# Residual sums formed in the attention stage, and loaded doubly buffered by the MLP stage

### What does this kernel compute?

```python
h  = einsum('bhid,oi,od->bho', x, weighted_sum, weight)     # token mixing
x0 = layernorm(h)                                           # no gain, no shift
n  = ln(x0, g1, beta1)
q, k, v = phi((n @ wq), proj), phi((n @ wk), proj), n @ wv  # 16 heads of 64
attn = causal_linear_attention(q, k, v) @ wo
x1 = x0 + attn
h  = h + x1 + (gelu(ln(x1, g2, beta2) @ w1 + b1) @ w2 + b2) # residual and MLP
h  = h + routed_ffn(layernorm(h))   # one shared expert, 8 routed experts, top 4, capacity
```

### Which lines change?

The attention stage keeps `h` and `x0` in four buffers each. VectorE, which scaled the projection out of PSUM into `at`, now adds it to `x0` in place. ScalarE adds `b2` to `h` in place, and GpSimd adds the new `x0` to that, in place too. Two arrays are stored where three were, both later than before. The MLP stage loads the two sums, each into two buffers, and uses them as they come; its two additions on GpSimd, and the one on ScalarE, are gone.

```diff
+AHEAD = 4
-        hT = sb("hT", [DT, HALF])
+        hT = sb("hT", [AHEAD, DT, HALF])
-        x0 = sb("x0", [DT, HALF])
+        x0 = sb("x0", [AHEAD, DT, HALF])
-        at = sb("at", [DT, HALF])
+        def place(u):
+            return (2 * u[0] + u[1]) % AHEAD
...
                 elif what[0] == "p":
                     step("project_read", after(u, -1), bank)
+                    step("residual", after(u, -1))
...
-            def store_h(u): ...
-            def store_x0(u): ...
-            def store_attention(u): ...
+            def store_sums(u):
+                sp.wait_ge(x1_ready, units(u, 1, 1))
+                sp.dma_start(rows("x0_dram", u), x0[:, place(u), :, :]).then_inc(x1_stored, 16)
+                sp.wait_ge(hx_ready, units(u, 1, 1))
+                sp.dma_start(rows("h_dram", u), hT[:, place(u), :, :]).then_inc(hx_stored, 16)
...
                 if not start:
-                    store_attention(after(u, -1))
+                    store_sums(after(u, -1))
...
             def h(u):                                              # ScalarE
                 act.wait_ge(tok_done, units(u, XS, XS))
-                if some(units(u, 1, 0)):
-                    act.wait_ge(h_stored, units(u, 16, 0))
-                    act.wait_ge(xc_ready, units(u, 1, 0))
+                if some(units(u, 1, 1 - AHEAD)):
+                    act.wait_ge(hx_stored, units(u, 16, 16 * (1 - AHEAD)))
...
             def normed(u):                                         # ScalarE
...
+                act.wait_ge(xc_ready, units(u, 1, 1))
+                act.wait_ge(mean_done, units(u, 1, 1))
+                for m in range(DT):
+                    nc.scalar.activation(hT[:, place(u), m, :], hT[:, place(u), m, :], ACT.Identity,
+                                         bias=b2[:, m:m + 1]).then_inc(hb_ready, 1)
...
             def x0_rows(u):                                        # VectorE
-                if some(units(u, 1, 0)):
-                    ve.wait_ge(x0_stored, units(u, 16, 0))
-                    ve.wait_ge(tn_ready, units(u, DT, 0))
+                if some(units(u, 1, 1 - AHEAD)):
+                    ve.wait_ge(x1_stored, units(u, 16, 16 * (1 - AHEAD)))
+                    ve.wait_ge(hx_ready, units(u, 1, 1 - AHEAD))
...
             def project_read(u, bank_no):                          # VectorE
-                nc.vector.tensor_scalar(at[:, :, :], pF[bank_no]..., 1 / WO_SCALE, None,
-                                        ALU.mult).then_inc(at_ready, 1)
+                nc.vector.scalar_tensor_tensor(x0[:, place(u), :, :], pF[bank_no]..., 1 / WO_SCALE,
+                                               x0[:, place(u), :, :], ALU.mult, ALU.add).then_inc(x1_ready, 1)
...
+            def residual(u):                                       # GpSimd
+                gp.wait_ge(x1_ready, units(u, 1, 1))
+                gp.wait_ge(h_ready, units(u, 1, 1))
+                gp.wait_ge(hb_ready, units(u, DT, DT))
+                nc.gpsimd.tensor_tensor(hT[:, place(u), :, :], hT[:, place(u), :, :], x0[:, place(u), :, :],
+                                        ALU.add).then_inc(hx_ready, 1)
...
# MLP stage
-        x0b, hb_in, atb = sb("x0b", [DT, T]), sb("hb_in", [DT, T]), sb("atb", [DT, T])
-        x1, hb, hx = sb("x1", [DT, T]), sb("hb", [DT, T]), sb("hx", [DT, T])
+        x1, hx = sb("x1", [2, DT, T]), sb("hx", [2, DT, T])
+        def load_sums(sp, i):
+            for dst, name, arrived in ((x1, "x0_dram", x1_in), (hx, "h_dram", hx_in)):
+                sp.dma_start(dst[:, i % 2, :, :], io[name][i].rearrange("t p n -> p t n")).then_inc(arrived[i % 2], 16)
...
             def load(i):                                           # SyncE
-                sp.wait_ge(x1_ready, count(i, DT, 0))
-                sp.wait_ge(hb_ready, count(i, DT, 0))
-                load_rows(sp, i)
+                if i >= 2:
+                    sp.wait_ge(mean2_done, count(i, 1, -1))
+                    sp.wait_ge(xc2_ready, count(i, DT, -DT))
+                    sp.wait_ge(hx_added, count(i, 1, -1))
+                load_sums(sp, i)
...
             def mean2(i):                                          # TensorE
-                pe.wait_ge(x1_ready, count(i, DT, DT))
+                arrived(pe, x1_in, i)
...
             def w2(i, js):                                         # TensorE
-                    pe.wait_ge(hx_ready, count(i, DT, DT))
+                    arrived(pe, hx_in, i)
...
-            def residual(i):                                       # ScalarE: hb <- hb_in + b2
-            def rows(i):                                           # GpSimd: x1 <- x0b + atb
-            def sums(i):                                           # GpSimd: hx <- hb + x1
```

More of the change, by code:

```diff
@@ L113, in attention_phase @@
         b1 = sb("b1", [DT])
+        b2 = sb("b2", [DT])
         blank = sb("blank", [ROW], U32)
@@ L155, in _ @@
                     sp.dma_start(b1[:, :], io["beta1"]).then_inc(loaded, 16)
+                    sp.dma_start(b2[:, :], io["b2"]).then_inc(loaded, 16)
                     sp.wait_ge(zeroed, 1)
@@ L159, in _ @@
                     sp.dma_start(proj2[DH:P, DH:P], io["proj"]).then_inc(proj_loaded, 16)
-                    sp.wait_ge(loaded, 96)
+                    sp.wait_ge(loaded, 112)
                     sp.wait_ge(proj_loaded, 64)
@@ L194, in _ @@
                                              scale=QK_SCALE).then_inc(qk_hi, 1)
-                    act.wait_ge(loaded, 96)
+                    act.wait_ge(loaded, 112)
                     nc.scalar.activation(wv_h[:, :, :], wv_w[:, :, :], ACT.Copy, scale=V_SCALE).then_inc(vo_hi, 1)
@@ L201, in _ @@
                     ve.memset(proj2[:, :], 0.0).then_inc(zeroed, 1)
-                    ve.wait_ge(loaded, 96)
+                    ve.wait_ge(loaded, 112)
                     for k in range(XK):
@@ L266, in attention_phase @@
         x0_ready, tn_ready, nh_ready, nl_ready = sem("x0_ready"), sem("tn_ready"), sem("nh_ready"), sem("nl_ready")
-        h_stored, x0_stored = sem("h_stored"), sem("x0_stored")
         qk_done, e_ready, z_read, f_ready, fh_ready, fl_ready = (
@@ L277, in attention_phase @@
             sem("kv_done"), sem("kva_zeroed"), sem("kva_ready"), sem("kvh_ready"), sem("kvl_ready"))
-        at_done, at_ready, at_stored = sem("at_done"), sem("at_ready"), sem("at_stored")
+        at_done, hb_ready, x1_ready, x1_stored, hx_ready, hx_stored = (
+            sem("at_done"), sem("hb_ready1"), sem("x1_ready1"), sem("x1_stored"), sem("hx_ready1"), sem("hx_stored"))
         NKV = 4 * (CH - 1)
         UNITS = 2 * SEQS
+        def place(u):
+            return (2 * u[0] + u[1]) % AHEAD
         def quad_heads(q):
@@ L445, in run @@
             step("project_read", (SEQS - 1, 1), LAST_BANK)
+            step("residual", (SEQS - 1, 1))
         block = ctx.enter_context(nc.Block())
@@ L480, in unit @@
                     clear_slots(u[0])
-                if after(u, 2)[0] < SEQS:
-                    store_x0(after(u, 2))
                 if not start:
-                    store_attention(after(u, -1))
+                    store_sums(after(u, -1))
                 if after(u, 4)[0] < SEQS:
@@ L487, in unit @@
                         load(after(u, 4), k)
-                if after(u, 3)[0] < SEQS:
-                    store_h(after(u, 3))
             for u in ((0, 0), (0, 1)):
@@ L495, in _ @@
             sp.dma_start(w2_w[:, :, :], io["w2"].rearrange("(t p) n -> p t n", p=P)).then_inc(mlp_loaded, 16)
-            store_h((0, 0))
-            store_x0((0, 0))
             for k in range(XS):
                 load((1, 0), k)
-            store_h((0, 1))
-            store_x0((0, 1))
             for k in range(XS):
                 load((1, 1), k)
-            store_h((1, 0))
             unit((0, 0), start=True)
@@ L509, in _ @@
                 unit((i, 1))
[L510 to L513, removed]
+            store_sums((SEQS - 1, 1))
+            sp.wait_ge(x1_stored, 16 * UNITS)
+            sp.wait_ge(hx_stored, 16 * UNITS)
             sp.wait_ge(mlp_loaded, 32)
@@ L543, in mean @@
                 for t in range(DT):
-                    mm = pe.matmul(pM[:, 0:HALF], ones[:, :], hT[:, t, :], start=(t == 0), stop=(t == DT - 1))
+                    mm = pe.matmul(pM[:, 0:HALF], ones[:, :], hT[:, place(u), t, :], start=(t == 0), stop=(t == DT - 1))
                 mm.then_inc(mean_done, 1)
@@ L561, in bank_free @@
                 elif kind == "p":
-                    pe.wait_ge(at_ready, units(w, 1, -1))
+                    pe.wait_ge(x1_ready, units(w, 1, -1))
             def features(w, n, bank_no, before):
@@ L698, in h @@
                 act.wait_ge(tok_done, units(u, XS, XS))
-                if some(units(u, 1, 0)):
-                    act.wait_ge(h_stored, units(u, 16, 0))
-                    act.wait_ge(xc_ready, units(u, 1, 0))
```

(104 more changed lines are left out.)

### Where does the old version spend its time?

How to read it: one execution, slowest core, us unless ns; L and a number is a source line. 1 busy time by engine, 2 the same in 40 slices (tenths; PEclk the granted TensorE clock), 3 DMA queues, 4 the chain that set the end, 5 groups by cost and what they waited for, 6 DMA issues and landing times. The chain is left out here.

```text
span 2629.0 us, 62761 instructions
## 1 busy us (share of the span) xinstructions
PE 2336.6 (89%) x23600; PEld 1793.7 (68%) x23600; DVE 1844.5 (70%) x4175; ACT 1524.4 (58%) x2858; POOL 1504.6 (57%) x1482
## 2 busy tenths in 40 slices
PE   3799999999999999999999986899899899895664
PEld 2588788888888888888888773565565555563553
DVE  2577777777777777777777763778877877875442
ACT  3566666666666666666666654655555555552232
POOL 1465565656656566565655551365565565566576
PEclk8999999999999999999999997999999999998887
DMA  4121121111211111111111002121121211110775
GB/s 152 45 63 59 42 67 59 42 63 59 67 38 63 42 42 42 38 47 40 39 41 38 14 10 79 51 72 58 68 70 54 72 63 43 62 30 17 156 140 71
DMA packets 115066, 152.30 MB, mean 58 GB/s; under 512 B 16537, under 2 KB 75917, under 8 KB 114768
## 3 DMA queue, kind: packets, MB, share of 16 engines
q1 hardware_dynamic: 88880, 124.46, 14.6%
q0 software_dynamic: 23808, 21.74, 4.7%
q10 hardware_dynamic: 2080, 2.10, 0.2%
HBM read 81.71 MB, written 90.96 MB: 66 GB/s over the span
## 5 line engine op out<-in xcount | busy, mean ns | idle before, releaser
L952 POOL TENSOR_TENSOR qkl<-fz,qkh 128x512 f16<-128x512 f32 x256 | 307.7, 1202 | 305.8 <-DVE qkh L849 305.8
L1871 POOL DMA_INDIRECT slot_dram<-xt,slot_u x256 | 261.6, 1022 | 75.3 <-issue 75.3
L521 PE MATMUL pF<-nh,qk_h 128*128 128x256 f16 x1024 | 280.5, 274 | 7.6 <-DVE nl L836 4.4
L522 PE MATMUL pF<-nh,qk_l 128*128 128x256 f16 x1024 | 279.9, 273 | 0.0
L523 PE MATMUL pF<-nl,qk_h 128*128 128x256 f16 x1024 | 279.9, 273 | 0.0
L964 POOL TENSOR_TENSOR ol<-on,oh 128x256 f16<-128x256 f32 x256 | 171.8, 671 | 153.2 <-ACT oh L786 153.2
L971 POOL TENSOR_TENSOR kvl<-kvacc,kvh 128x260 f16<-128x260 f32 x192 | 150.2, 782 | 108.2 <-ACT kvh L794 108.2
L763 ACT ACTIVATE sh<-sm 128x512 f16<-128x512 f32 x256 | 159.3, 622 | 84.9 <-DVE sm L872 84.9
L740 ACT ACTIVATE rz<-pF 128x512 f32<-128x512 f32 x256 | 150.7, 589 | 82.3 <-PE pF L523 78.1
L846 DVE SCALAR_TENSOR_TENSOR fz<-pF,ez 128x512 f32<-128x512 f32 x256 | 175.1, 684 | 29.7 <-ACT ez L746 27.6
L521 PE MATMUL pS<-qkh 64*128 64x128 f16 x1024 | 187.7, 220 | 0.9 <-DVE sm L872 0.9
(11 more groups left out here) (306 smaller groups left out, 8598.8 us busy)
## 6 DMA issues: line engine op xcount, KB each, us to landing
xs<-in_x SPq DMA_DIRECT2D x128, 256.0 KB, 2.6
slot_dram<-blank SPq DMA_DIRECT2D x8, 1360.0 KB, 6.0
xg<-slot_dram SPq DMA_DIRECT2D x40, 272.0 KB, 3.3
h_dram<-hT SPq DMA_DIRECT2D x32, 256.0 KB, 2.1
x_dram<-x SPq DMA_DIRECT2D x32, 256.0 KB, 2.1
at_dram<-at SPq DMA_DIRECT2D x32, 256.0 KB, 2.2
x0b<-x_dram SPq DMA_DIRECT2D x16, 512.0 KB, 4.1
atb<-at_dram SPq DMA_DIRECT2D x16, 512.0 KB, 5.1
```

The source lines that it names most:

```text
L521: pe.matmul(out, wh, mh, start=first, stop=False, skip_group_check=True)
L522: pe.matmul(out, wl, mh, start=False, stop=False, skip_group_check=True)
L952: nc.gpsimd.tensor_tensor(qkl[:, pair:pair + 2, cols], fz[:, n % 2, :, :], qkh[:, pair:pair + 2, cols], ALU.subtract).then_inc(fl_ready, 1)
L1871: nc.gpsimd.indirect_dma_start(io["slot_dram"], bass.IndirectOffsetOnAxis(slot_u[:, i % XT, c, k:k + 1], 0), xt[:, i % XT, c, :], None, bo ...
```

### How fast was the old version?

| | before |
|---|---|
| median of 3 runs | 2639.12 us (2633.96 to 2643.52) |
| profiled execution, its own time | 2630.7 us |
| profiled execution, span from first to last instruction | 2629.0 us |
| TensorE busy | 2336.6 us (89%), clock 0.957 |
| VectorE busy | 1844.5 us (70%) |
| ScalarE busy | 1524.4 us (58%) |
| GpSimd busy | 1504.6 us (57%) |
| HBM read, written | 81.71 MB, 90.96 MB |

### Faster or slower?

The edit saved 2.8% of the run time.

The changed kernel takes 2562.82 us (median of 8 runs, 2559.11 to 2567.27) against 2633.44 us for the kernel before in the same session: a ratio of 0.9721, interval 0.9704 to 0.9738. That is 70.6 us less. The profiled execution spans 2561.1 us, TensorE's mean clock in it is 0.966.

What follows compares the result with a forecast made beforehand. It took attention as bound by TensorE and the MLP stage as held by one wait a sequence, VectorE limiting the gain. Sum: 2639 - 66 - 3 + 5 = 2575 us, 2550 to 2608 in eight of ten cases.

Steps and rivals of the forecast that it cites:

- the wait sets the pace of the MLP stage: MLP stage: TensorE's mean matmuls over x1 stand 46.3 us in 13 waits behind GpSimd's addition, one wait a sequence.
- the wait costs 3.56 us and the slow restart 1.90 us: MLP stage, at the mean matmuls: both should go, about 5.5 us a body, 76 us over some 14 bodies.
- VectorE would limit the gain to 4.7 us a body: MLP stage: VectorE's 6.7 us of waits bound how early TensorE can be; 4.7 us a body taken, 66 us.
- the first mean would lose GpSimd's 2.6 us: Start of the MLP stage: the first mean no longer has GpSimd's 2.6 us; 3 us off in the sum.
- attention would pay 5 us, 0.15 us in each half sequence: Attention stage: late operands from the added GpSimd and ScalarE work, 0.15 us in each of 32 half sequences, 5 us.
- The way to a slower kernel, attention held up by all of the added work: Attention: in-order queues delay TensorE 86 us while VectorE gives back all but 20 us in MLP: 2705 us; slower 0.04.

### Why the prediction came out right, and which terms were off

The main cause: TensorE stood idle once in every body of the MLP stage, behind GpSimd's additions that formed x1, and came back at half clock. The change lets x1 arrive by DMA a body ahead, and the distance between two bodies falls from 49.2 us on average to 43.6 us; over the stage that is 700.6 us to 624.1 us from the first matmul of the first mean to the last one of the last, 76.5 us. Attention gives some of it back, and 70.6 us are left. The forecast was 2575 us, the measured time 2562.82 us.

- **That the wait sets the pace of the MLP stage: right, and shown.** The kernel before took 2634.7 us beside these runs. With four idle GpSimd additions put back into the changed kernel at the old place, the kernel took 2566.3 us; with one semaphore wait more, so that TensorE's mean waits for them, it took 2625.9 us. And the kernel before, with the same additions moved earlier in the body and nothing taken out, took 2559.4 us.
- **That the wait costs 3.56 us and the slow restart 1.90 us, about 5.5 us a body: right.** Fourteen bodies made 76 us of it, and 76.5 us came. The 13 whole bodies lost 5.6 us each on average, and the four mean matmuls went from 3.78 to 1.88 us, as read. The bodies were not alike, though: the one that was read took 50.1 us, since the first matmuls of the product behind the mean ran at half clock too (0.63 us each for 0.38), which the sum left out, and the next one 48.9 us.
- **That VectorE would limit the gain to 4.7 us a body: wrong.** This is the step that failed, and the 66 us of it should have been 76. By the prediction's own rows VectorE had 6.7 us of waits a body to give (4.5 us for TensorE's routing counts, 2.3 us for `gh`, the GELU's output from ScalarE), more than the 5.5 us needed, so the cut to 4.7 had no row behind it. VectorE also got shorter work. Four routing instructions that ran beside GpSimd's additions took 1.37 to 1.42 us each and take 0.425 us without them, nearly 4 us a body; so it gave up only the wait for `gh`, and that for the counts is still 4.4 us. That shrinking was not needed: with the additions put back, the four took 1.15 to 1.20 us, the wait for `gh` was gone and that for the counts fell to 1.7 us, and TensorE stayed busy 300 of 300 us. Of the 6.7 us some 5 were used.
- **That the first mean would lose GpSimd's 2.6 us: about right.** TensorE's wait there fell from 18.7 to 15.6 us.
- **That attention would pay 5 us, 0.15 us in each half sequence: low by about half.** The last read of the projection comes 7.7 us later in the profile of the changed kernel, and with the attention half of the change alone the kernel was 12 us slower (6 to 15). The end of attention moves by 9 us between two profiles of the old code, but up to the 29th of the 32 reads these two agree to 0.1 us, and there the four profiles of the new code are 5.9 to 9.2 us longer. Some 4 us of that come in steps of 0.3 to 0.4 us, one a sequence: GpSimd's new addition delays the instruction that VectorE's cast then runs into, and TensorE's pause grows from 1.03 to 1.38 us. The rest comes in one to three larger steps per execution, some 1.6 us more each, where TensorE's clock falls to half for a moment; in neither profile of the old code does it fall there. Why it falls is open. The 1.7 to 2.8 us that the new code loses ahead of the first read aren't traced, and the last three half sequences differ more between the two profiles of the old code than between old and new. The read of the projection itself costs nothing (679 ns either way).
- **The way to a slower kernel, attention held up by all of the added work: it did not come.** Between 700 and 1350 us GpSimd is busy 408.96 us for 394.69 and ScalarE 447.71 us for 438.09, while TensorE is busy 634.93 us for 635.88: they had room for nearly all of the added work.

So the sum came out 12 us too long: 10 us too little from the MLP stage, 3 us or more too little charged to attention, and 5.7 us because the median of eight runs of the kernel before was 2633.44 us, where the prediction started from the 2639.12 us of the first three.

### What carries over to other kernels?

When the limiting engine waits for the same small operand in every round, look first at where its producer stands in that engine's own queue: here the additions stood late in the round, behind work that they didn't need, and moving them up the order, with no buffer and no array changed, gave as much as removing them (2559.4 us against 2562.8, ratios of 0.971 and 0.972 to the kernel before). Price such a hole as the wait plus what runs at the lower clock behind it, and don't cut the estimate for another engine while its measured idle time in the same round is larger than the hole. Work that is moved to engines with idle time isn't free when they share something with a third: ask which instruction it lands beside.

### What did the runs show of the hardware?

VectorE's instructions with two inputs in SBUF waited here for GpSimd's additions. A 128x256 comparison, product or sum took 0.425 us with no GpSimd addition beside it, and 1.15 to 1.42 us beside a row of them, which is about the length of one of those (1.18 us on tiles that were ready, 1.35 us in the kernel before). The 0.425 us were taken beside GpSimd's indirect DMAs, in the changed kernel, so these didn't lengthen it to anything near that. The Trainium skill, "SBUF — State Buffer", section "Who interferes with whom", states it as a rule: a VectorE instruction with two SBUF inputs contends with a GpSimd instruction that reads SBUF; its section "Summary: rules for kernel authors" adds that whoever issues second is blocked until the first has ended. The traces agree: four instructions of 0.425 us took 1.15 us and more each, one GpSimd addition apiece.

TensorE's clock didn't fall after every pause. Behind idle times of 2.67 to 2.68 us the mean's four matmuls took 1.96 us in one body (granted clock 1.00) and 3.39 and 3.21 us in its neighbours (0.57 and 0.59), 46.52 us of body for the one and 47.97 us for the body before it; with no pause the clock stayed at full through 300 us. At the level of 2.4 GHz the four took 1.88 us in this kernel, at 1.2 GHz 3.78 us.
